# Prefix of a one-core vision tower: 128-row scores, one run of unread matmuls removed and two added, a later table load

### What does this kernel compute?

```python
# L0_tok: h1 = layernorm(tokens @ Wp1 + bp1, lnp_g, lnp_b)
h1 = jax.nn.silu(h1)
return h1 @ Wp2 + bp2

# L0_ffn, on layernorm(h)
q = (x @ Wq_pk).reshape(b, n, P, HEADS, DIM_KEY).transpose(2, 0, 1, 3, 4)
sim = jnp.einsum('pbnhd,pkhd->pbnhk', q, pk_keys)
scores, idx = jax.lax.top_k(sim, PK_TOPK)            # 16 of 64, for each of two key halves
score = scores[0][..., :, None] + scores[1][..., None, :]
final_scores, pk_idx = jax.lax.top_k(score, 16)
final_scores = jax.nn.softmax(final_scores, axis=-1)
k = jnp.einsum('bnhk,bnhkd->bnhd', final_scores, keys_table[ind])
v = jnp.einsum('bnhk,bnhkd->bnhd', final_scores, values_table[ind])
# causal attention with q, k, v and @ Wo follows
```

### What does the change do?

The centred tokens and the key product get 128-partition tiles whose upper 64 partitions GpSimd zeroes at the start; `pair_scores` multiplies over all 128 rows (late units too). The three unread matmuls ahead of SiLU's turn go. TensorE takes the variances of the two token halves between the first score units rather than both after unit 0, and ScalarE reads unit 0 out ahead of the second deviation and loads exp's table after unit 2. Nine unread matmuls are put between `x2_spread` and the first `turn_first`, behind a wait for unit 9's read-out, and three ahead of the first gather.

```diff
@@ -108,7 +108,7 @@
 MOE_P = 10
 SEMS = """
 in_x in_tokp in_p64 in_p128 in_const in_keys in_wqo in_moe in_moe_w in_fir
-ones_ready diag_ready rep_done rep_out cls_stat pool_chain dve_chain
+ones_ready zeros_ready diag_ready rep_done rep_out cls_stat pool_chain dve_chain
 tl_out tl_stat tl_std tl_nrm tl_turned tl_in silu_in silu_e silu_out uf_done tok_ready cls_ready
 ssm_exp ssm_n2 ssm_rn ssm_r2 ssm_r ssm_r0 ssm_rinv ssm_ri2 ssm_phase ssm_wc ssm_bx ssm_g ssm_q ssm_y res_flat rest_ready
 lnf_mean lnf_xc lnf_sq lnf_var lnf_std lnf_rinv x2_spread
@@ -222,10 +222,12 @@
         g_sb = part(kv[:], [128, NB, T])
         res = sb("res", [D, FLAT])
         x1 = part(zbc[:], [D, TOK + 1])
-        x2 = sb("x2", [D, FLAT])
-
-
-        m_sb = sb("m_sb", [D, 2 * H * NK])
+        x2_all = sb("x2_all", [128, FLAT])
+        x2 = x2_all[0:D]
+
+
+        m_all = sb("m_all", [128, 2 * H * NK])
+        m_sb = m_all[0:D]
         xz = sb("xz", [D, 2 * H - 1])
         sim = part(kv[:], [128, H // 2, NTILE, 2, 2, NK], stage=1)
         simc = sb("simc", [128, 3, NK])
@@ -414,6 +416,10 @@
             nc.gpsimd.memset(eps_sb[:, 2:3], -SHIFT)
             nc.gpsimd.memset(eps_sb[:, 1:2], BN_EPS)
             nc.gpsimd.memset(eps_sb[:, 0:1], EPS).then_inc(s.ones_ready, 1)
+            pool.wait_ge(s.ones_ready, 1)
+            nc.gpsimd.memset(x2_all[D:128], 0.0)
+            nc.gpsimd.memset(m_all[D:128], 0.0).then_inc(s.zeros_ready, 1)
+            pool.wait_ge(s.zeros_ready, 1)
 
             tt, ts = nc.gpsimd.tensor_tensor, nc.gpsimd.tensor_scalar
             pool.wait_ge(s.in_const, 16)
@@ -581,11 +587,11 @@
                 act.wait_ge(s.lnf_xc, i + 1)
                 nc.scalar.activation(lnw[:, 1, a:b], x2[:, a:b], ACT.Square).then_inc(s.lnf_sq, 1)
             nc.scalar.copy(xz[:, H - 1:H], x2[:, CLS:FLAT]).then_inc(s.xz_ready, 1)
-            for i, (a, b) in enumerate(((0, 3), (3, NTILE + 1))):
+            def deviation_lnf(i, a, b):
                 act.wait_ge(s.lnf_var, i + 1)
                 nc.scalar.activation(rsd[:, a:b], ps[:, 4 + i, a:b], ACT.Sqrt, bias=eps_sb[:, 0:1]).then_inc(s.lnf_std, 1)
-            preload_exp(2)
-
+
+            deviation_lnf(0, 0, 3)
             def pair_scores_out(i, p, u, bank):
 
                 act.wait_ge(s.unit_done, i + 1)
@@ -642,8 +648,11 @@
                 else:
                     second_out(i, p, j - 3, 6)
 
-            for u in range(3):
-                pair_scores_out(u, 0, u, u)
+            pair_scores_out(0, 0, 0, 0)
+            deviation_lnf(1, 3, NTILE + 1)
+            pair_scores_out(1, 0, 1, 1)
+            pair_scores_out(2, 0, 2, 2)
+            preload_exp(2)
             class_scores_out(3, 3)
             for half in range(2):
                 second_out(4 + half, 0, half, 4 + half)
@@ -1311,7 +1320,6 @@
                               pkw_sb[DK * q:DK * q + DK, 1, g], start=True, stop=True)
                 last.then_inc(s.pk_m, 1)
             bias_first(2, 6)
-            keep_busy(3, 3)
             pe.wait_ge(s.silu_out, 1)
             turn_tokens(TOK_H, he, 1).then_inc(s.tl_turned, 1)
             pe.wait_ge(s.tl_in, 4)
@@ -1359,8 +1367,8 @@
                 bank_free(i, bank)
                 for n in range(2):
                     lo = (2 * u + n) * TILE
-                    last = mm(ps[:, bank, 256 * n:256 * n + 256].rearrange("p (k c) -> p k c", k=2), x2[:, lo:lo + TILE],
-                              m_sb[:].rearrange("d (k c) -> d k c", k=2)[:, :, p * 128:(p + 1) * 128], start=True, stop=True)
+                    last = mm(ps[:, bank, 256 * n:256 * n + 256].rearrange("p (k c) -> p k c", k=2), x2_all[:, lo:lo + TILE],
+                              m_all[:].rearrange("d (k c) -> d k c", k=2)[:, :, p * 128:(p + 1) * 128], start=True, stop=True)
                 last.then_inc(s.unit_done, 1)
 
             def class_scores(i):
@@ -1419,10 +1427,12 @@
 
             pe.wait_ge(s.pk_mc, 4)
             pe.wait_ge(s.lnf_xc, 1)
+            pe.wait_ge(s.zeros_ready, 1)
             pair_scores(0, 0, 0)
-            for half in range(2):
-                token_vars(half)
+            token_vars(0)
+            pe.wait_ge(s.lnf_xc, 2)
             pair_scores(1, 0, 1)
+            token_vars(1)
             pair_scores(2, 0, 2)
             class_scores(3)
             turn_second(4, 0, 0)
@@ -1435,6 +1445,8 @@
                 last = mm(ps[0:D, 4 + n // 3, n % 3 * TILE:(n % 3 + 1) * TILE], rinv[:, n:n + 1].broadcast_to([128, D]), ident,
                           start=True, stop=True)
             last.then_inc(s.x2_spread, 1)
+            pe.wait_ge(s.unit_out, 10)
+            keep_busy(9, 1)
             for half in range(2):
                 turn_first(0, half)
             for half in range(2):
@@ -1650,6 +1662,7 @@
                         step(h, c // HALF_CH)
 
             pe.wait_ge(s.timed_ready, 1)
+            keep_busy(3, 4)
             pe.sem_inc(s.res_att, 1)
             pe.sem_inc(s.vw_done, 1)
             for h in range(H):
```

### What does the profiler show before the change?

How to read it: one execution, slowest core, us unless ns; L and a number is a source line. 1 busy time by engine, 2 the same in 40 slices (tenths; PEclk the granted TensorE clock), 3 DMA queues, 4 the chain that set the end, 5 groups by cost and what they waited for, 6 DMA issues and landing times.

```text
span 550.0 us, 8491 instructions
## 1 busy us (share of the span) xinstructions
PE 531.1 (97%) x2104; PEld 311.8 (57%) x2104; DVE 428.9 (78%) x1552; ACT 380.0 (69%) x876; POOL 446.6 (81%) x350
## 2 busy tenths in 40 slices
PE   4999799999999999999999999999999999999997
PEld 3547455555555556555655565656555655566543
DVE  3357778978988998899889989998987867775234
ACT  3325566878787778778878696878787878754162
POOL 5821598999999999999999999999999999930000
PEclk9995689999999999999999999999999999999999
DMA  8001987899888989999989889998998888400000
GB/s 245 1 2 37 329 274 254 258 320 307 302 275 272 291 299 284 325 308 318 309 278 309 280 278 291 298 288 273 284 318 280 283 263 277 122 2 2 0 1 14
DMA packets 50017, 125.79 MB, mean 229 GB/s; under 512 B 5760, under 2 KB 6480, under 8 KB 49968
## 3 DMA queue, kind: packets, MB, share of 16 engines
q1 hardware_dynamic: 49680, 124.96, 70.8%
q10 hardware_dynamic: 288, 0.30, 0.2%
HBM read 123.43 MB, written 1.80 MB: 228 GB/s over the span
## 4 chain that ended last, share of the span: by engine, by line
PE 77%; DVE 13%; ACT 5%; issue 3%; POOL 1%; DMA 1%; SPq 0%; DVEq 0%; ACTq 0%; POOLq 0%
PE ps L1451 52%; DVE rings L1051 6%; PE ps L1569 3%; PE ps L1362 2%; ACT ps L706 2%; PE ps L1292 2%; PE ps L1488 1%; PE ps L1485 1%; PE ps L1497 1%; PE ps L1598 1%; PE ps L1467 1%; PE ps L1399 1%; PE ps L1643 1%; PE ps L1518 1%; PE ps L1606 1%
## 5 line engine op out<-in xcount | busy, mean ns | idle before, releaser
L507 POOL TENSOR_TENSOR rings<-sp_sb,s0t 128x770 f32<-128x770 f32 x256 | 420.6, 1690 | 20.5 <-ACT s0t L625 17.0
L1451 PE MATMUL ps<-rings,tab_sb 128*128 128x384 f32 (+1 forms) x1024 | 362.6, 499 | 4.7 <-issue 3.1
L706 ACT ACTIVATE ps<-rings,eps_sb 128x384 f32<-128x384 f32 (+1 forms) x512 | 278.6, 576 | 85.1 <-DVE rings L1051 76.0
L1051 DVE SCALAR_TENSOR_TENSOR rings<-rings,ps 128x384 f32<-128x384 f32 (+1 forms) x512 | 260.6, 550 | 54.1 <-ACT ps L706 46.9
L1451 PEld LDWEIGHTS ps<-rings,tab_sb 128*128 128x128 f32 x1024 | 183.8, 191 | 140.7 <-DVE rings L1051 37.6
L943 DVE MATCH_REPLACE8 zbc<-zbc,kv 128x64 f32<-128x64 f32 x96 | 19.2, 209 | 0.0
L1362 PE MATMUL ps<-m_sb,x 64*128 64x256 f32 x48 | 17.7, 517 | 0.1
L939 DVE MAX8 zbc<-kv 128x8 f32<-128x64 f32 x96 | 15.9, 212 | 2.4 <-ACT kv L595 2.2
L773 ACT ACTIVATE sp_sb<-ps,bn 128x386 f32<-128x386 f32 x16 | 10.4, 670 | 8.5 <-PE ps L1598 5.2
L947 DVE MAX8 zbc<-zbc 128x8 f32<-128x64 f32 x98 | 16.2, 213 | 0.0
L1569 PE MATMUL ps<-s0t 128*128 128x386 f32 x44 | 16.1, 501 | 0.0
(11 more groups left out here) (305 smaller groups left out, 543.4 us busy)
## 6 DMA issues: line engine op xcount, KB each, us to landing
sp_sb<-s1d SPq DMA_DIRECT2D x256, 385.0 KB, 4.6
tab_sb<-in_table SPq DMA_DIRECT2D x64, 256.0 KB, 5.0
zbc<-zd SPq DMA_DIRECT2D x8, 384.5 KB, 6.0
s1d<-s0t SPq DMA_DIRECT2D x4, 385.0 KB, 5.5
s0t<-in_moe_w SPq DMA_DIRECT2D x5, 256.0 KB, 4.9
zbc<-in_pkw SPq DMA_DIRECT2D x1, 256.0 KB, 4.0
wqo_sb<-in_wqo SPq DMA_DIRECT2D x1, 256.0 KB, 4.2
const_sb<-in_const ACTq DMA_DIRECT2D x1, 224.5 KB, 3.6
```

The source lines that it names most:

```text
L507: tt(d_sb[:, c % ND], sp_sb[:, c % NS], s0r[:, h % 2], ALU.add).then_inc(s.dp_ready, 1)
L706: nc.scalar.activation(ps[:, a, 0:hi - lo], d_sb[:, c % ND, lo:hi], ACT.Exp, bias=eps_sb[:, 2:3]).then_inc(s.e_ready, 1)
L1051: nc.vector.scalar_tensor_tensor(w_sb[:, c % NW, lo:hi], d_sb[:, c % ND, lo:hi], 0.0, ps[:, a, 0:hi - lo], ALU.is_ge, ALU.mult).then_inc(s ...
L1451: last = mm(ps[:, 4 + a, 0:hi - lo], tab_sb[:, c // GRP, c % GRP], w_sb[:, c % NW, lo:hi], start=(c == 0), stop=(c == 2 * CH - 1))
```

### How long did it take before?

| | |
|---|---|
| time, median of 3 runs | 548.89 us (545.92 to 551.27) |
| profiled execution: own time, span | 551.81 us, 550.0 us |
| TensorE busy, share of span | 531.1 us, 97% |
| GpSimd busy | 446.6 us, 81% |
| VectorE busy | 428.9 us, 78% |
| ScalarE busy | 380.0 us, 69% |
| chain that ended last | PE 77%, DVE 13%, ACT 5%, issue 3% |

### What happened to the run time?

The kernel now needs 0.66% less time.

The changed kernel takes 545.98 us (median of 22 runs, 545.00 to 550.68) against 550.32 us of the kernel before in the same comparisons (22 runs, 545.64 to 553.28). The ratio over the comparisons is 0.9934, 95% interval 0.9914 to 0.9953: faster by 0.66%, some 3.6 us (the two medians are 4.3 us apart), where 5.9 us was forecast. The profiled execution took 545.97 us.

What follows compares the result with a forecast made beforehand. GpSimd's 256 adds were taken as the loop's bound. First add 3.3 us earlier (2.0, 0.9, 0.4) plus 2.5 us fewer waits made 5.8, from 548.9 to 543.0 us, range 538.5 to 548.5.

Steps and rivals of the forecast that it cites:

- GpSimd's adds are the bound, and the gain is an earlier first add plus fewer waits: In the loop: 256 adds busy 420.6 us; the gain is first add 3.3 us earlier plus 2.5 of 3.5 us waits.
- Removing three unread matmuls ahead of SiLU's turn gives 2.0 us: Before the first add: six records of 0.69 us hold TensorE until 23.2 us; turn about 2.4 us earlier, counted as 2.0.
- The earlier read-out and the later table load give 0.9 us: At top-k's start, 44.1 us: 1.97 us idle, exp's 1.28 us table load ahead of the first read-out; counted as 0.9 us.
- The cut's turn at full clock gives 0.4 us: At the cut, ahead of the first add: its turn running at full clock saves about 0.4 us.
- The clock held into the loop takes away 2.5 of 3.5 us of waits: At the loop's start: if the clock holds, first gathers stop falling behind; 2.5 of GpSimd's 3.5 us of waits go.
- The way to the other side: Clock falls in variances or scores, nine unread matmuls delay the cut's turn some 6 us: about 551; slower by over 1%, 0.09.

### Why the gain was smaller than forecast

The main cause of the gain is the score matmuls over 128 rows, through the clock that they keep or win back. With that part alone the kernel before took 0.58% less (547.42 us, ratio 0.9942), and with all of the change 0.66% less (0.9934). With SiLU's turn and the order of the variances, the first read-out and exp's table alone it took the same (0.9998), and with everything but the 128 rows 0.38% more (553.08 us). The 128-partition tiles and their zeroing stayed in these two kernels with 64-row scores, so they are not the gain. What the 128 rows remove are GpSimd's waits behind its first add: 3.5 and 2.7 us in two traces of the kernel before, none in the changed one or with the 128 rows alone. With the 128 rows alone the end of the kernel is 0.9 us longer (66.3 us behind GpSimd's last add against 65.4), so the traces account for some 2 of its 3.2 us, whose interval is 1.8 to 4.6. The waits go with the clock at the start of the loop: with 64-row scores and the added unread matmuls, where the clock was back at 1.00 by 60 us, they were 0.4 us. That trace's first add also came 7.3 us later than in the changed kernel, so this one row argues for the clock and does not prove it.

The gain fell short of the forecast because the 2.0 us for SiLU's turn were not there, and because the end of the kernel took back 1.0 us that the forecast had left out, while the waits gave 1.0 us more than was counted. An estimate from these terms, 5.8 - 2.0 - 1.0 + 1.0, is 3.8 us, near the 3.6 of the ratio.

Point by point:

- **GpSimd's adds are the bound, and the gain is an earlier first add plus fewer waits.** Right: the 256 adds take 420.4 us after and 420.6 before.
- **Removing three unread matmuls ahead of SiLU's turn gives 2.0 us.** This is the term that failed: it measured nothing that shows. Put back into the changed kernel, the three left it at 546.20 us against 545.98, with ratios to the kernel before of 0.9916 and 0.9934. Without them, but with 64-row scores and no added unread matmuls, the ratio was 0.9998, and its interval (0.9972 to 1.0025) has room for 1.5 us at most, for this term and the next together. The prediction took their six records of 0.69 us as pure delay, from one execution in which all six ran at 1.2 GHz and did not raise the clock. The turn does start 2.06 us earlier without them (20.90 against 22.96 us), but that is no gain where they raise the clock for what follows. With them put back the six took 3.82 us because the clock rose during them, the turn and the products behind it ran faster, and the product that the state-space part waits for ended 0.14 us later than without them (28.26 against 28.12 us). Of four traces with the three matmuls, the six records took 4.21 us in the one that the prediction read and 3.50 to 3.82 in the others; the centred tokens began at 38.22 us in that one and at 35.76, 36.01 and 36.30 in the others. In four traces without the three they began at 36.01 to 36.79. So the 2 us belonged to one execution. The Trainium skill, page "TensorE: Matmul & The Clock Gate", section "Part 1: The HAM clock gate (the "warmup" mystery)", states that the lower clock is the default and that activity releases it, and that how many matmuls run slow at the start differs from run to run; these rows agree.
- **The earlier read-out and the later table load give 0.9 us.** Right in the traces: from the second half of the centred tokens to the end of the first maxima it is 7.25 us before (39.07 to 46.32) and 6.40 after (37.01 to 43.41); from there to the cut it is 12.14 us in both, so faster scores brought nothing more there, as forecast. It needs the clock, though. With 64-row scores and no added unread matmuls the clock fell between 38 and 39 us, the second variances stood behind slow scores, and the same stretch was 8.21 us (36.85 to 45.06); with 64-row scores and the added ones it fell only between 41 and 42 us, and the stretch was 6.40 again (37.63 to 44.03).
- **The cut's turn at full clock gives 0.4 us.** From the cut to the first add it is 2.07 us before (58.46 to 60.53) and 1.92 after (55.55 to 57.47), so it gave 0.15 instead of 0.4.
- **The clock held into the loop takes away 2.5 of 3.5 us of waits.** Right in kind and somewhat low: all 3.5 are gone. It was credited to a clock that never falls; it needs less. Without the twelve added unread matmuls the clock fell in TensorE's idle time, and GpSimd's waits stayed at zero, with 547.04 us.
- **The way to the other side, the clock falling all the same so that the nine unread matmuls last 12 us instead of 6 and hold the cut back by 6 us, 551 us.** With 64-row scores and the unread matmuls the cut's turn came at 62.92 instead of 55.60 us and the kernel took 553.08. The price came out near, in part by luck: the nine took only 7.31 us instead of 6.07, since the clock rose during them, and the rest is that they started 6.6 us later, behind slow scores. The 128 rows are what keeps the changed kernel from it.
- **Not foreseen: 1.0 us at the end.** From GpSimd's last add to the end of the span it is 65.4 us before and 66.4 after. After the last gathers TensorE's instructions in the changed kernel's trace are 7.25 to 7.27 us earlier than in the trace of before, up to the gate products of 8 rows (529.47 against 536.73 us); the span ends only 5.8 us earlier. Behind those products the clock falls in the changed kernel, and not in the kernel before. Stretches of the tail, before and then after:

```profile
536.00:538.00 2.00, 2.00 (x14) 1.62 (x12) 1.02 (x2) 1.04 (x2) 0.00 (x0) 1.00 0.00 0
538.00:540.00 2.00, 1.79 (x6) 0.71 (x6) 1.66 (x4) 0.82 (x2) 0.00 (x0) 1.00 0.00 0
```

```profile
530.00:532.00 2.00, 2.00 (x9) 1.43 (x8) 1.48 (x4) 0.00 (x0) 0.00 (x0) 0.72 0.00 0
532.00:534.00 2.00, 2.00 (x5) 1.00 (x4) 1.63 (x4) 0.68 (x2) 0.00 (x0) 0.50 0.00 0
```

The mean clock was 0.997 in 18 of 22 executions of the changed kernel, which is about this one fall (0.003 x 544 us = 1.6 us of clock lost). The one execution at 1.000 took 545.51 us, 0.5 less than the median. Neither of the two traces of the kernel before has this fall, and all six traces of changed kernels do. These six share the 128-partition tiles and their zeroing at the start, and not the 128 rows, the order or the unread matmuls, each of which one of them lacks. Why the clock falls is open.

The traces' sum is 3.1 us (first add) + 3.5 (waits) + 0.2 (the adds themselves) - 1.0 (from GpSimd's last add to the end) = 5.8, which is how far apart the two profiled executions are. The forecast of 5.9 us matched that pair in part by luck, as the waits gave 1.0 us more than was counted and the end took 1.0 back. But the trace of the kernel before that it was read from was one of the longer executions, 551.81 us against a median of 550.32, with a first add 2 us later than in another execution. The terms were about right for that execution; 2.0 us of them were not the kernel's. The prediction then took them off 548.9 us, the median of three runs, and not off the 551.81 us of the execution that they were read from; that would have given 546.0 us, and the changed kernel's median is 545.98.

### What carries over to other kernels?

Unread matmuls ahead of a wait are a delay and a warm-up at once; what they cost is known only from a run without them, since the matmuls behind them get shorter. Before sizing a term from one execution's clock, read a second trace of the same kernel, and see whether the records of the same matmul have the same length. Half-height matmuls can be padded with zero rows at little cost (four score records took 1.13 us at the full clock over 64 rows and over 128), which is worth trying where the clock is low and another engine waits for it; here that alone made the kernel 0.58% faster, and the whole change 0.66%.

### What did the runs show of the hardware?

TensorE lost the clock while it was busy: with scores of 64 rows it was busy 4.00 of 4.00 us in stretch after stretch at 0.50 from about 42 to 55 us, in both traces of the kernel before and in the two runs with 64 rows. In the changed kernel the same scores over 128 rows, the upper half zeros, ran at 1.00. The Trainium skill, page "TensorE: Matmul & The Clock Gate", section "Part 1: The HAM clock gate (the "warmup" mystery)", puts the lower clock with an idle engine and the higher one with a busy one; its idle side is seen here too (6.36 us idle, then 1.54 us for six records that take 0.87 at the full clock), while a busy engine was not enough for the higher clock: there the measurement differs.

The granted clock reads 1.00 in the first 28 us of every trace, but in the trace that the prediction was read from a 128x384 record took 0.69 us there and 0.34 in the loop; in a second trace of the same kernel the records shortened within these 28 us (3.50 us for six, against 4.21), with no step in the column. In these traces, up to the first fall that is recorded, the length of a known record tells the clock, and the column does not.
